# Layer 2 of a max-aggregating graph convolution by selection matmuls and gathered pairs as layer 1, and the experts after the choice on the chosen rows, added to the output by DMA

### Which function is being tuned?

```python
N, E, D = (1250, 20000, 512)
def _graph_conv_max(x, src, dst, W_rel, b, W_root):
    agg = jax.ops.segment_max(x[src], dst, num_segments=N)
    agg = jnp.where(jnp.isfinite(agg), agg, 0.0)
    return agg @ W_rel.T + b + x @ W_root.T
h = jax.nn.relu(_graph_conv_max(_layernorm(x), src, dst, W1_rel, b1, W1_root))
h = jax.nn.relu(_graph_conv_max(h, src, dst, W2_rel, b2, W2_root))
x = x + h
...
x_flat, NX, F, C = _layernorm(x), 8, 256, 512
probs = jax.nn.softmax(x_flat @ Wr, axis=0)
vals, idx = jax.lax.top_k(probs.T, C)
selected = x_flat[idx]
h = jax.nn.gelu(jnp.einsum('ecd,edf->ecf', selected, W1) + b1[:, None, :], approximate=False)
out_e = jnp.einsum('ecf,efd->ecd', h, W2) + b2[:, None, :]
weighted = vals[..., None] * out_e
output = jnp.zeros_like(x_flat).at[idx.reshape(-1)].add(weighted.reshape(-1, Dd))
x = x + output
```

### Which lines change?

Layer 2 takes layer 1's form: it uses the same one-hot selections and the same lists of left-over neighbours, the selections' operands being read back from HBM and split into three bf16 parts after layer 1. The separate root product of layer 2, formerly done in layer 1 and sent through HBM, is now done in layer 2's tiles. The expert work leaves layer 2. After the choice, a list of 512 nodes is built for each expert (selection matmuls over one-hot rows), their normalized rows are gathered from HBM by 4 indirect DMAs, turned by TensorE, put through that expert, weighted, and added into the output, which already holds the sum of input and layer 2, by 4 indirect DMAs that add. The adds of one expert wait until those of the one before have landed.

```diff
+                for k in range(PAIR):
+                    g.indirect_dma_start(ring[:, h * PAIR + k, :], None, tables[l],
+                                         bass.IndirectOffsetOnAxis(ic[:, j * PAIR + k:j * PAIR + k + 1], 0))\
+                        .then_inc(s_gather[l][j], 16)
...
+            def vec_tile(k):
+                q = k % NQ
+                both = v.value_load(both1[0:1, q:q + 1], min_val=MINP // 2 - 2, max_val=NQ * LCAP // 2 * 64)
+                lo, m = both // 64, both % 64
+                if k:
+                    v.wait_ge(S["fin"], k)
+                    v.sem_inc(S["apart_v"], 1)
+                pool_pair(lo, cap[:, q:q + 1])
+                pe_pair(k, 0)
+                pe_pair(k, 1)
+                pool_pair(lo + 1)
+                pe_pair(k, 2)
+                pe_pair(k, 3)
+                pool_pair(lo + 2)
+                pe_pair(k, 4)
+                if l and q:
+                    add_and_moments(q - 1)
+                with v.Fori(3, m) as i:
+                    pool_pair(lo + i)
+                pe_pair(k, 5)
+                if l and q:
+                    normalize(q - 1)
+                pool_pair(lo + m)
+                pe_pair(k, 6)
+                pe_pair(k, 7)
+                pe_pair(k, 8)
+                pool_pair(lo + m + 1)
+                pe_pair(k, 9)
+                v.wait_ge(S["done"], first_pair + lo + m + (SUBS + 2))
+                v.sem_inc(S["apart_v"], 1)
+                v.wait_ge(S["pa"], k * PAIRS + PAIRS)
+                v.sem_inc(S["apart_v"], 1)
+                v.tensor_tensor(acc[:, :, :], acc[:, :, :], accg, ALU.max).then_inc(S["merge"], 1)
+                v.wait_ge(S["merge"], NQ + 3 * q + 1 if l else q + 1)
+                if k:
+                    v.wait_ge(S["aT"], k)
+                if l == 0:
+                    v.tensor_tensor(agg[:, :], acc[:, 0, :], acc[:, 1, :], ALU.max).then_inc(S["fin"], 1)
+                    if q == 0:
+                        v.wait_ge(S["fin"], 1)
+                        cv.link(v.tensor_copy(carry[:, :], agg[:, :]))
...
+            if l:
                 v.wait_ge(S["fin"], NQ)
+                v.wait_ge(S["pairs"], NQ * PAIRS)
+                n_high2 = {}
+                for i, (c0, c1) in enumerate(HPARTS):
+                    v.wait_ge(s_hx[i], 32)
+                    for c in range(c0, c1):
+                        cv.link(v.tensor_scalar(hx[0:CN, c, :], hx[0:CN, c, :], TOP, None, ALU.min))
+                        n_high2[c] = cv.do(v.tensor_copy(hot[0:CN, c, 0, :], hx[0:CN, c, :]))
...
+            for q in range(NQ):
+                vec_tile(l * NQ + q)
...
+            def pe_tile(k):
+                q = k % NQ
+                pairs(k, (0, 1))
+                neighbours(k - 1)
+                pairs(k, (2,))
+                neighbours_product(k - 1, (0, 1))
+                pairs(k, (3,))
+                neighbours_product(k - 1, (2, 3))
+                pairs(k, (4, 5, 6))
+                if l:
+                    turn_rows(q - 1)
+                pairs(k, (7,))
+                if l:
+                    logits(q - 1)
+                own(k)
             if l == 0:
...
+                def middle2(c):
+                    b = banks2[c % 3]
+                    if c >= 3:
+                        after(t, ca, n_low2[c - 3])
+                    after(t, cv, n_high2[c])
+                    ct.do(t.matmul(b[0:CN, :], ident[0:CN, 0:CN], hx[0:CN, c, :], start=True, stop=False))
+                    after(a, ct, ct.do(t.matmul(b[0:CN, :], nident[0:CN, 0:CN], hot[0:CN, c, 0, :], start=False, stop=True)))
+                    n_mid2[c] = ca.do(a.activation(hot[0:CN, c, 1, :], b[0:CN, :], ACT.Copy))
+                def low2(c):
+                    b = banks2[c % 3]
+                    after(t, ca, n_mid2[c])
+                    ct.do(t.matmul(b[0:CN, :], ident[0:CN, 0:CN], hx[0:CN, c, :], start=True, stop=False))
+                    ct.do(t.matmul(b[0:CN, :], nident[0:CN, 0:CN], hot[0:CN, c, 0, :], start=False, stop=False))
+                    after(a, ct, ct.do(t.matmul(b[0:CN, :], nident[0:CN, 0:CN], hot[0:CN, c, 1, :], start=False, stop=True)))
+                    n_low2[c] = ca.do(a.activation(hot[0:CN, c, 2, :], b[0:CN, :], ACT.Copy))
+                t.wait_ge(S["h"], NQ)
+                middle2(0)
+                middle2(1)
+                for c in range(NC):
+                    low2(c)
+                    if c + 2 < NC:
+                        middle2(c + 2)
+                    if 1 <= c < 9:
+                        after(t, ca, n_low2[c - 1])
+                        pairs(NQ, (c - 1,))
+                after(t, ca, n_low2[NC - 1])
+            own(l * NQ)
+            for q in range(1, NQ):
+                pe_tile(l * NQ + q)
+            neighbours(l * NQ + NQ - 1)
+            neighbours_product(l * NQ + NQ - 1)
...
+            def act_tile_2(k):
+                q = k - NQ
+                aggregate(k)
+                if q + 2 < NQ:
+                    one_hot(k + 2, k % 2)
+                if q < NX - 1:
+                    a.dma_start(w2s[:, q, :, :], fw2[q, :, :].rearrange("(c p) d -> p c d", p=P)).then_inc(S["fw"], 16)
+                if q == NQ - 1:
+                    a.activation(warm[:, 1:2], shm[:, :], ACT.Exp).then_inc(S["warm"], 1)
+                a.wait_ge(S["xn"], q + 1)
+                a.dma_start(xnd[q * P:q * P + P, :], xin[:, :]).then_inc(S["xns"], 16)
                 a.wait_ge(S["nT"], q + 1)
                 a.activation(xnT[:, :, :].rearrange("p c m -> p (c m)"), pt0, ACT.Copy).then_inc(S["nTe"], 1)
                 a.wait_ge(S["lg"], q + 1)
...
+        def build_list(e):
+            cv.do(v.tensor_tensor(listed[e % 2], vals[:, :, e, :].unsqueeze(3).to_broadcast([P, NQ, 7, 4]),
+                                  inblock[:, :, e, :].unsqueeze(2).to_broadcast([P, NQ, 7, 4]), ALU.mult))
+            n_listed[e] = cv.do(v.tensor_tensor(oned[e % 2], lane[:, :, e:e + 1].to_broadcast([P, NQ, P]),
+                                                lanes.unsqueeze(1).to_broadcast([P, NQ, P]), ALU.is_equal))
...
+        def sum_list(e):
+            after(t, cv, n_listed[e])
+            if e >= 2:
+                after(t, cv, n_read[e - 2])
+            if e == 1:
+                after(t, ca, n_b1c)
+            for q in range(NQ):
+                n_list[e] = ct.do(t.matmul(sums[e % 2], oned[e % 2][:, q, :],
+                                           listed[e % 2][:, q, :, :].rearrange("p v b -> p (v b)"),
+                                           start=q == 0, stop=q == NQ - 1))
...
+        def read_list(e):
+            m = fetched[:, e % 2, :]
+            after(v, ct, n_list[e])
+            n_read[e] = cv.link(v.tensor_copy(m, sums[e % 2]))
+            cv.do(v.scalar_tensor_tensor(slot_of[:, e, :], m[:, 4:8], float(P), m[:, 0:4], ALU.mult, ALU.add))
+            cv.do(v.scalar_tensor_tensor(node_of[:, e, :], m[:, 8:12], 32.0, m[:, 12:16], ALU.mult, ALU.add))
+            cv.link(v.tensor_tensor(weight_of[:, e, :], m[:, 16:20], m[:, 20:24], ALU.add))
+            n_lists_of[e] = cv.do(v.tensor_tensor(weight_of[:, e, :], weight_of[:, e, :], m[:, 24:28], ALU.add))
...
+        def turn(e):
+            t.wait_ge(s_rowsin[e % 2], 64 * (e // 2) + 64)
+            for b in range(4):
+                if 4 * e + b >= 2:
+                    t.wait_ge(S["xte"], 4 * e + b - 1)
+                four((pt0, pt1)[b % 2], rows_e[e % 2][:, b, :], "xt")
+        def up(e):
+            t.wait_ge(s_w1[e], 16)
+            t.wait_ge(S["xte"], 4 * e + 4)
+            if e:
+                t.wait_ge(S["ge"], 2 * e)
+            for f in range(FC):
+                for c in range(C):
+                    ins = t.matmul(pp[0][:, f, :], w1s[:, e, c, f * P:f * P + P], rowsT[e % 2][:, c, :],
+                                   start=c == 0, stop=c == C - 1)
+                ins.then_inc(S["hb"], 1)
+        def down(e):
+            t.wait_ge(S["ge"], 2 * e + 2)
+            home, lo = next((m, lo) for m, lo, hi in b2homes if lo <= e < hi)
+            for b in range(4):
+                if 4 * e + b >= 2:
+                    t.wait_ge(S["oe"], 4 * e + b - 1)
+                t.matmul(pp[1][:, b % 2, :], ones3[:, :], home[:, (e - lo) * D:(e - lo + 1) * D], start=True, stop=False)
+                for f in range(FC):
+                    ins = t.matmul(pp[1][:, b % 2, :], hidden[e % 2][:, f, b * P:b * P + P], w2s[:, e, f, :],
+                                   start=False, stop=f == FC - 1)
+                ins.then_inc(S["ob"], 1)
+        def gelus(e):
+            for f in range(FC):
+                a.wait_ge(S["hb"], 2 * e + f + 1)
+                a.activation(hidden[e % 2][:, f, :], pp[0][:, f, :], ACT.Gelu, bias=b1c[:, e * FC + f:e * FC + f + 1])\
+                    .then_inc(S["ge"], 1)
+        def weigh(e):
+            for b in range(4):
+                if b == 0 and e >= 2:
```

(183 more changed lines are left out.)

810 lines of the change are left out of this document (198 added, 612 removed).

### What did one profiled run look like?

The page is one execution under the profiler, slowest core; times in us unless marked ns, Lnnn a source line. Parts: engine busy times, 40 slices in busy tenths (PEclk is TensorE's granted clock), DMA queues, the critical chain, the costliest instruction groups (busy, mean ns, idle before and its releaser), DMA issues.

```text
span 1072.1 us, 12509 instructions
## 1 busy us (share of the span) xinstructions
PE 774.5 (72%) x2339; PEld 359.3 (34%) x2358; DVE 716.7 (67%) x1428; ACT 269.7 (25%) x436; POOL 631.9 (59%) x627
## 2 busy tenths in 40 slices
PE   0148258888887867753069999978879696957997
PEld 0034114433333423321024444433434342423443
DVE  4759867777678667752576666664747576645977
ACT  0274242332132312001012223221222121222331
POOL 5650366556564676564777777777777777660012
PEclk9769579999999988977569999899889797986989
DMA  5830666666765676568777887887878787885296
GB/s 135 300 115 1 231 170 194 184 200 201 221 180 179 195 227 168 164 210 273 199 206 240 261 295 237 237 279 229 259 225 271 217 275 225 263 246 201 77 372 281
DMA packets 114789, 231.67 MB, mean 216 GB/s; under 512 B 53596, under 2 KB 58080, under 8 KB 111255
## 3 DMA queue, kind: packets, MB, share of 16 engines
q0 software_dynamic: 46304, 149.99, 46.4%
q1 hardware_dynamic: 54346, 38.56, 12.1%
q10 hardware_dynamic: 14092, 42.57, 10.9%
HBM read 196.18 MB, written 37.49 MB: 218 GB/s over the span
## 4 chain that ended last, share of the span: by engine, by line
DMA 28%; DVE 20%; PE 19%; issue 16%; POOL 9%; ACT 3%; POOLq 2%; DVEq 1%; SPq 1%; ACTq 0%; PEld 0%
DMA mem<-tab,ic 25%; POOL mem L884 7%; PE pp L1243 6%; PE pp L1575 4%; PE prow L1159 3%; PE pl L1174 2%; DVE acc L940 2%; DVE weights L951 2%; DVE acc L1004 2%; PE prow L1144 2%; DVE mem L1441 2%; DVE mem L608 1%; POOLq L881 1%; DVE weights L953 1%; DVE acc L989 1%
## 5 line engine op out<-in xcount | busy, mean ns | idle before, releaser
L884 POOL DMA_INDIRECT mem<-tab,ic x524 | 551.0, 1052 | 260.5 <-issue 156.9
L1004 DVE TENSOR_TENSOR acc<-acc,mem 128x512 f32<-128x512 f32 x338 | 226.5, 693 | 167.1 <-SPq L845 152.0
L940 DVE TENSOR_TENSOR acc<-acc,pp 128x1024 f32<-128x1024 f32 x90 | 109.7, 1219 | 70.6 <-PE pp L1243 68.7
L1194 PE MATMUL pp<-weights,xnT 128*128 128x512 f32 x320 | 153.8, 625 | 0.0
L1212 PE MATMUL pp<-weights,mem 128*128 128x512 f32 x320 | 142.4, 592 | 0.0
L1243 PE MATMUL pp<-weights,LT 128*128 128x512 bf16 x290 | 76.3, 405 | 49.0 <-DVE acc L942 16.7
L951 DVE TENSOR_TENSOR weights<-weights,mem 128x1024 f32<-128x1024 f32 x83 | 101.4, 1222 | 9.8 <-SPq L845 5.3
L1243 PE MATMUL pp<-weights,slots 128*128 128x512 bf16 x291 | 73.8, 392 | 32.4 <-DVE acc L940 22.3
L1159 PE MATMUL prow<-weights,aggT 128*128 128x512 f32 x152 | 86.6, 713 | 7.2 <-ACT aggT L1350 6.5
L1212 PEld LDWEIGHTS pp<-weights,mem 128*128 128x128 f32 x320 | 59.9, 190 | 71.0 <-issue 71.0
L1194 PEld LDWEIGHTS pp<-weights,xnT 128*128 128x128 f32 x320 | 59.9, 197 | 70.7 <-issue 70.7
(11 more groups left out here) (342 smaller groups left out, 903.2 us busy)
## 6 DMA issues: line engine op xcount, KB each, us to landing
yd<-mem ACTq DMA_DIRECT2D x18, 1024.0 KB, 5.7
weights<-yd SPq DMA_DIRECT2D x9, 2048.0 KB, 14.0
mem<-tab,ic POOLq DMA_INDIRECT x524, 3.9
weights<-in_L_ffn_W SPq DMA_DIRECT2D x9, 512.0 KB
weights<-in_L_ffn_W ACTq DMA_DIRECT2D x7, 512.0 KB
LT<-ttd ACTq DMA_DIRECT2D x5, 640.0 KB, 6.0
slots<-ttd ACTq DMA_DIRECT2D x5, 640.0 KB, 6.1
ic<-idxf SPq DMA_DIRECT2D x175, 1.0 KB, 3.5
```

The source lines that it names most:

```text
L884: g.indirect_dma_start(rings[l][:, j, :], None, table, bass.IndirectOffsetOnAxis(ic[:, j:j + 1], 0)).then_inc(s_gather[j], 16)
L940: v.tensor_tensor(acc[:, :, :], acc[:, :, :], pp[j % 2][:, :, :], ALU.max).then_inc(S["pa"], 1)
L1004: v.tensor_tensor(acc[:, side, :], acc[:, side, :], rings[l][:, bass.ds(r % SLOTS, 1), :].rearrange("p a d -> p (a d)"), ALU.max).then_inc ...
L1194: ins = t.matmul(ph[w % 2].rearrange("p (e f) -> p e f", e=2), xnT[:, c, :], w1s[:, 2 * w:2 * w + 2, c, :], start=False, stop=c == C - 1)
```

### What were the times without the change?

| | us |
|---|---|
| median of three runs | 1067.61 (1067.5 to 1074.46) |
| the profiled execution: time / span of the trace | 1073.86 / 1072.1 |
| busy: TensorE / VectorE / ScalarE / GpSimd | 774.5 / 716.7 / 269.7 / 631.9 |
| granted TensorE clock, mean | 0.875 of full |

### What was expected?

Three successive stages, layer 2 bound by its gathers: -136 us up to the choice, 106 us more behind it (156 replacing 49.5), net -30 us from 1067.6, so 1036 us; range 985 to 1075.

### What happened to the run time?

Slower: a run takes 8.6% more time than it did.

The changed kernel takes 1158.37 us (median of 10 runs, 1153.35 to 1167.67) against 1067.39 us: a ratio of 1.0859, 95% interval 1.082 to 1.0897.

What follows compares the result with a forecast made beforehand.

Steps and rivals of the forecast that it cites:

- the price of turning and products in an expert's step: Behind the choice: turning and products at 3.44 us for eight, within about 17.5 us for each of six experts, 105 us.
- The last expert: End of the stage behind the choice: 9 us, then 8 us for the last adds' landing.
- the way to the end of the first: Start of the stage behind the choice: lists, first gather and first expert, about 34 us.
- The mechanism of the step: Behind the choice: each expert's gather is issued only after the adds of the expert two earlier; step about 17.5 us.
- Layer 1's tile pays a similar load today: Layer 2's nine tiles: own product, layer norm and logits still allow about 320 us, saving about 113 us.
- The passage: Between the layers: splitting the features ahead of layer 2's first tile costs 6 us over today's first tile.
- Layer 1 was right in sign: Layer 1: losing layer 2's 46.7 us root product saves perhaps 24 us on its path; shorter list preparation gives 5 us.
- the choice: Between layer 2 and the experts' new stage: the choice stays as it is.
- The way to lose that the forecast named: Behind the choice: adds hold gathers behind them in the queue, an expert's step takes 26 us: 1088 us; slower 0.13.

### Why was the prediction wrong?

The forecast was 1036 us, faster; the changed kernel took 1158 us against 1067 us. The main cause of the measured outcome: the experts' work on TensorE, which the kernel before ran beside layer 2's gathers and the choice, now stands bare behind the choice. That stage takes 205 us in the trace where the old combination took 52 us, and with everything behind the choice left out the changed kernel took 956.3 us, 202 us less. The experts have fewer rows to do (4096 chosen ones instead of 10,240), but before they ran in time that layer 2's gathers took anyway: TensorE was busy 262 us with the experts' products in layer 2's nine tiles, and in the chain of waits of these 433 us the largest shares are the gathers' landings (DMA), time in which an engine waited for nothing that the profile shows (issue), and the gathers' issues (POOL). No line of TensorE is among those listed:

```profile
by line: DMA mem<-tab,ic 49.0%; issue 23.6%; POOL mem L884 16.2%; DVE acc L1004 4.4%; POOLq L881 2.6%; SPq L820 1.1%; DVEq L1004 0.6%; POOLq L877 0.4%; POOLq L887 0.4%; SPq L849 0.3%; SPq L845 0.2%; POOLq L882 0.2%; POOLq L878 0.2%; POOLq L
```

No run put the experts back beside the new layer 2.

Of the 122 us between forecast and result some 49 lie behind the choice, 51 to 56 in layer 2, 8 to 14 in the passage between the layers, and the rest in layer 1. (The forecast's own terms add up to 1038 us, not 1036.) Two steps failed: the price of turning and products in an expert's step, and the assumption that a tile of layer 2 costs what one of layer 1 does.

- **The price of a product was read at half.** The forecast took "3.44 us for eight" products from a line of the chain of waits with a count of 8. In these traces an f32 product of 512 columns leaves two records: the first product of the experts in the kernel before (first line) has 10 tiles x 4 pairs of experts x 4 = 160 such products and shows 320 records.

```profile
L1194 PE MATMUL pp<-weights,xnT 128*128 128x512 f32 x320 | 153.8, 625 | 0.0
L1212 PE MATMUL pp<-weights,mem 128*128 128x512 f32 x320 | 142.4, 592 | 0.0
```

  So four products take 3.44 us, 0.86 us each, and one expert's two sets of eight take 7.1 and 8.9 us (the second with the bias). This is the failed term of the stage behind the choice. A step, from the end of one expert's second product to the end of the next one's, was forecast at 17.5 us: 8.4 us for four adds and four gathers, a landing of 4 us, and so 5.1 us for turning and products. It took 23.9 (the second product ends at 1002.9 for the first expert and at 1146.0 for the seventh, six steps): from the end of a second product to the next gathered rows 10.3 to 12.0 us, against the 12.4 forecast, and then turning and a second product 11.6 to 14.6 us, against 5.1. The last expert took 16.6 instead of 9 us, the way to the end of the first 39 instead of 34 us; 156 us were forecast for the stage and 205 measured.
- **The mechanism of the step was right, and it is the smaller part.** As forecast, each gather stood behind the adds of the expert two earlier. With the gathers issued ahead of the adds the kernel took 1128.9 us, 29.5 us less, and a step 18.8 us; TensorE was then busy for 92 of 95 us. So of the 24 us of a step some 5 were this order, and the rest is TensorE's work, which alone is longer than the whole step of the forecast.
- **"Layer 1's tile pays a similar load today" failed.** From this the forecast gave layer 2 320 us for nine tiles; they took 371 to 376 us (433 before). Layer 1 shows why the comparison did not hold: rid of layer 2's root product (the product with the tile's own rows, 46.7 us) and its transposes, its nine tiles went only from 312 us to between 292 and 298 us. VectorE and TensorE pass two PSUM banks (TensorE's output memory) back and forth in a tile, and these runs fit a tile set not by an engine's load but by what delays the next exchange. Two pieces of layer 2 were tested: with the layer norm's moments and root left out the kernel took 1115.1 us, 43 us less; with the own rows' product behind the last selections instead of between the last two it took 1126.5 us, 32 us less, as VectorE's waits for TensorE in front of its maxima over the selections fell from 76.3 to 41.5 us. The two were not tried together, nor the second in layer 1, which has the same order.
- **The passage was forecast 6 us longer and is 14 to 20 us longer** (67.7 to 74.2 us against 54.1). The trace shows where, though no run tested it: layer 1's outputs are scattered only after the last gathers, one issue at a time (the tenth at 476.2), then read back, cut into parts, and VectorE begins the first tile at 501.6 (start us, length us).

```profile
476.22 0.97 POOL L848 DMA_INDIRECT tab<-mem,nodeo  x1 [0.30 <-issue]
...
483.21 0.43 DVE L988 TENSOR_SCALAR weights<-weights 125x512 f32<-125x512 f32 x1 [20.21 <-DMA weights<-tab]
...
501.56 1.28 DVE L899 SCALAR_TENSOR_TENSOR weights<-carry,cap,mem 128x1024 f32<-128x1024 f32 x1 [0.67 <-issue]
```

- **Layer 1 was right in sign, and somewhat less than forecast**: 14 to 20 us where 24 were forecast, and 3 of the 5 us ahead of it; the choice was forecast unchanged and nearly is (51.5 against 53.2 us).
- **The way to lose that the forecast named did not happen.** It held that adds keep the gathers back in the DMA queue and a step takes 26 us. The step came near, 23.9 us, for another reason: issued right behind the adds, the experts' gathers landed 3.8 us after their issue (median, at most 4.5), and 3.6 us (at most 4.3) when they were issued ahead of them. An add landed 5.2 us after its issue (median). The Trainium skill, in DMA: Bandwidth & Descriptors, "Rules for kernel authors", says that an accumulate must wait for the semaphore of an earlier one on the same bytes. The kernel obeys that, and no run here shows what happens without it.

With both orders changed at once (the experts' gathers ahead of the adds; layer 2's turning and own product behind the selections) the kernel took 1095.2 us, still 2.8% over the kernel before (1.99 to 3.66%): the two orders explain 63 of the 91 us, and what is left is the bare TensorE work of the experts less what layers 1 and 2 save.

### What carries over to other kernels?

Work that runs in another stage's waits costs little, however wasteful; moved to where nothing runs beside it, it costs its full length, even at 40% of the rows. So price it by the engine's busy time at its new place before counting what the old stage saves. Before multiplying a mean from the trace, check its count against the number of operations that the code issues. In a loop where two engines pass two buffers back and forth, put independent work behind the last exchange, not between two, and let a queue in order issue what others wait for ahead of what only finishes.

### What did the runs show of the hardware?

- An adding indirect DMA costs GpSimd more issue time than a plain one: 1.57 us median for the 32 adds into the output against 0.96 us for the 10 plain scatters to the same tensor, both of 128 rows of 2 KB (the last plain one of 98).
- TensorE's clock fell around some of the short waits, and their length does not tell which. In the changed kernel 16 transposes behind a wait of 4.75 us took 3.87 us, and the second product's first block behind them 2.8 instead of 2.0 us; the window of that step shows a granted clock of 0.86, between the levels of 1.2 and 2.4 GHz. Behind a wait of 3.12 us in the next step they took 3.87 us again (0.88); behind one of 3.22 us in the step after it 1.10 and 1.25 us, each for half of them (0.98). With the waits gone the clock stayed at 1.00, the full 2.4 GHz, over 95 us.

```profile
1014.80 3.87 PE L1026 MATMUL prow<-ident,mem 128*128 128x128 f32 x16 [4.75 <-DMA mem<-xnd,slot_of]
...
1038.99 3.87 PE L1026 MATMUL prow<-ident,mem 128*128 128x128 f32 x16 [3.12 <-DMA mem<-xnd,slot_of]
```

- The largest wait shown in front of an engine was not the one that set the tile: 98 us of TensorE's waits in layer 2's nine tiles were put down to the normalized rows. With the own rows' product moved they stayed at 98 us while the kernel got 32 us faster; with the turning of these rows moved too they were gone, 95.5 us of waits for VectorE's maxima stood in their place, and the time changed by some 2 us (1126.5 to 1124.7 us, with ranges that overlap).
